# A decoder layer's last stage: GpSimd scales the probabilities before the factors of the third norm

## The diff under test

In GpSimd's program of the last stage, the block under `if real(s)` that multiplies the exponentials of tile s with their row weights is moved ahead of the block under `if real(p)` that makes the factors of the third norm of tile p. No instruction is added, removed or changed, and no other engine's program changes.

```diff
--- before.py
+++ after.py
@@ -1454,6 +1454,11 @@
                     pool.wait_ge(y_done, y + 2)
                     r = xr[:, y % RING, :]
                     pool.tensor_tensor(r, r, gbe[:, :], ALU.add).then_inc(yb_done, 1)
+                if real(s):
+                    pool.wait_ge(rw_done, s + 1)
+                    pool.tensor_tensor(ex[:, s % 4, :, :], ex[:, s % 4, :, :],
+                                       rw[:, s % 2, :].unsqueeze(2).to_broadcast([P, HEADS, KEYS]),
+                                       ALU.mult).then_inc(pr_done, 1)
                 if real(p):
                     q = p % 2
                     pool.wait_ge(va3_done, p + 1)
@@ -1463,11 +1468,6 @@
                     pool.wait_ge(rs3_done, p + 1)
                     pool.tensor_tensor(nb3[:, q:q + 1], nm3[:, q:q + 1], rs3[:, q:q + 1], ALU.mult)\
                         .then_inc(nb3_done, 1)
-                if real(s):
-                    pool.wait_ge(rw_done, s + 1)
-                    pool.tensor_tensor(ex[:, s % 4, :, :], ex[:, s % 4, :, :],
-                                       rw[:, s % 2, :].unsqueeze(2).to_broadcast([P, HEADS, KEYS]),
-                                       ALU.mult).then_inc(pr_done, 1)
                 if s == ROWS7_AT + SUBS - 1:
                     ln_factors(pool, ROWS7)
```

## The computation

```python
x = x + _L0_attn_ref(_layernorm(x), ...)     # gated convolution block, the first stages of the kernel
# cross attention: 4096 rows, 8 heads of 64, 64 keys for each batch
q, k, v = split(inputs_q @ Wq + bq), split(inputs_kv @ Wk + bk), split(inputs_kv @ Wv + bv)
scores = jnp.where(mask, q @ k.T * scale, -1e30)
probs = jax.nn.softmax(scores, axis=-1)
x = x + where(wipe, 0, probs @ v) @ Wo + bo
# routed layer, 8 experts that share We, at most 512 rows for each
h = _layernorm(x)                            # "the third norm"
probs = softmax(h @ Wg); best = argmax(probs); gate = max(probs)
kept = location of the row in its expert < 512        # a running count over all rows before
x = x + where(kept, gate * (h @ We + be), 0)
```

## The kernel as it stood

| | |
|---|---|
| time, median of 3 runs | 1290.57 us (1290.56 to 1291.93) |
| the profiled execution | 1292.91 us, its span 1290.8 us |
| TensorE busy | 1251.7 us, 97% of the span |
| VectorE, ScalarE, GpSimd busy | 60%, 46%, 41% |
| TensorE's waits for the scaled probabilities from 960 us on | 9.2 us, 7 times, longest 4.4 us |
| GpSimd's waits for the variance in that stretch | 70.6 us, 32 times, longest 6.7 us |
| TensorE busy, 1000 to 1020 us | 14.06 of 20 us |
| TensorE busy, 1020 to 1030 us | 9.83 of 10 us, mean granted clock 0.76 |
| TensorE busy, 1140 to 1220 us | 80.0 of 80 us, granted clock 1.00 |

### Its profile

One profiled execution on the slowest core, in us unless ns is written; L12 is line 12 of the kernel. 1 busy time (PEld: TensorE's weight loads), 2 busy tenths in 40 slices (PEclk: granted clock), 3 DMA queues, 4 the chain that ended last, 5 costly groups with the idle time before them and its releaser, 6 DMA issues. The chain is left out here.

```text
span 1290.8 us, 20161 instructions
## 1 busy us (share of the span) xinstructions
PE 1251.7 (97%) x6852; PEld 638.0 (49%) x6852; DVE 779.0 (60%) x1864; ACT 593.1 (46%) x1440; POOL 535.1 (41%) x509
## 2 busy tenths in 40 slices
PE   5999999999999999999999999999999899999997
PEld 1455455445545543554554455455454355445553
DVE  5866358535735752563585366358566677767776
ACT  5643244315324431542353253244347566667664
POOL 1424314513432450343144134324403478778774
PEclk8999999999999999999999999999999899999999
DMA  9700112103011210302121030114130344454332
GB/s 339 243 10 2 33 49 83 33 33 68 31 33 50 82 34 34 66 33 33 50 82 32 35 73 26 33 50 112 69 131 1 91 124 119 111 143 117 93 83 66
DMA packets 128004, 94.55 MB, mean 73 GB/s; under 512 B 105888, under 2 KB 106656, under 8 KB 123936
## 3 DMA queue, kind: packets, MB, share of 16 engines
q1 hardware_dynamic: 127040, 93.18, 25.4%
q10 hardware_dynamic: 864, 0.08, 0.0%
HBM read 44.48 MB, written 24.12 MB: 53 GB/s over the span
## 5 line engine op out<-in xcount | busy, mean ns | idle before, releaser
L70 PE MATMUL bank<-xT,in_w 128*128 128x512 f16 x512 | 194.9, 381 | 4.0 <-DVE work L925 2.6
L71 PE MATMUL bank<-xT,in_w 128*128 128x512 f16 x512 | 194.7, 380 | 0.0
L72 PE MATMUL bank<-xT,in_w 128*128 128x512 f16 x512 | 194.5, 380 | 0.0
L203 POOL TENSOR_TENSOR xn<-xn 128x512 f16<-128x512 f32 x60 | 69.3, 1160 | 159.2 <-ACT xn L199 159.2
L1105 POOL TENSOR_TENSOR hsum<-hsum,hh 128x512 f32<-128x512 f32 x48 | 61.1, 1272 | 164.6 <-DVE hh L960 164.6
L830 ACT ACTIVATE work<-bank 128x512 f16<-128x512 f32 x64 | 37.3, 582 | 161.0 <-PE bank L72 161.0
L852 ACT ACTIVATE hT<-hh 128x512 f16<-128x512 f32 x64 | 40.3, 630 | 142.6 <-DVE hh L960 142.6
L964 DVE SCALAR_TENSOR_TENSOR hT<-hh,hT 128x512 f16<-128x512 f32 x64 | 73.8, 1153 | 44.5 <-ACT hT L852 44.5
L70 PE MATMUL bank<-hT,conv_fc_w 128*128 128x512 f16 x256 | 97.0, 379 | 0.0
L71 PE MATMUL bank<-hT,conv_fc_w 128*128 128x512 f16 x256 | 97.0, 379 | 0.0
L72 PE MATMUL bank<-hT,conv_fc_w 128*128 128x512 f16 x256 | 97.0, 379 | 0.0
(11 more groups left out here) (264 smaller groups left out, 3166.5 us busy)
## 6 DMA issues: line engine op xcount, KB each, us to landing
xs<-in_x_dram SPq DMA_DIRECT2D x8, 1024.0 KB, 5.7
x_scratch<-xs SPq DMA_DIRECT2D x8, 1024.0 KB, 3.9
out_dram<-xs SPq DMA_DIRECT2D x32, 256.0 KB, 2.3
x2t_scratch<-mT SPq DMA_DIRECT2D x7, 1024.0 KB, 3.9
xs<-x_scratch SPq DMA_DIRECT2D x24, 256.0 KB, 3.1
xT<-x2t_scratch SPq DMA_DIRECT2D x4, 1024.0 KB, 5.2
x2T_odd<-x2t_scratch SPq DMA_DIRECT2D x3, 1024.0 KB, 5.4
stage<-in_fc_wT_dram SPq DMA_DIRECT2D x2, 1024.0 KB, 9.5
```

Of the source, the lines that this page charges most:

```text
L70: pe.matmul(out, l_hi, r_hi, start=start and n == 0, stop=False)
L71: pe.matmul(out, l_hi, r_lo, start=False, stop=False)
L72: mm = pe.matmul(out, l_lo, r_hi, start=False, stop=stop and n == last)
L203: eng.tensor_tensor(xhl[:, s % 2, 1, :], xf[:, s % 2, :], xhl[:, s % 2, 0, :], ALU.subtract)\
```

## Timing with the edit

Run time went down by 0.58%.

| | before | after |
|---|---|---|
| time, median | 1291.25 us (1290.56 to 1292.92, 4 runs) | 1284.30 us (1284.26 to 1284.54, 4 runs) |
| ratio after to before | | 0.9942, 95% interval 0.9930 to 0.9955 |
| span of the profiled execution | 1290.8 us | 1282.2 us |
| TensorE's waits for the scaled probabilities from 980 us on | 9.2 us, 7 times | none |

The change takes 6.95 us off by the medians. The spans of the two profiled executions differ by 8.6 us, but 1.8 us of that lies ahead of the stage that was changed, where the programs are the same: in the trace before, 8 matmuls near 512 us ran at the lower clock, in the trace after none did.

What follows compares the result with a forecast made beforehand. TensorE was taken to bound the last stage, with gains only where transposes wait for GpSimd's product. 1290.6 less 4.0 at the stage's start and 1.3 in steps 16 to 20 gave 1285.3 us, range 1282.0 to 1288.6.

Steps and rivals of the forecast that it cites:

- TensorE bounds the ordinary steps: Ordinary steps of the last stage: 8.56 us each with no gap on TensorE, so the earlier product gains 0.
- The factors slip by under 0.1 us: Ordinary steps on GpSimd: the 1.04 us product fits between weights at 1151.61 and variance at 1152.67; gain 0.
- the way to a slower kernel: Product beside VectorE's statistics delays the power by 0.55 us; some 28 steps lose 0.15 us: 1293.5 us; slower, chance 0.04.
- The start of the stage, booked at 4.0 us: Product ends near 1015.6, ending TensorE's 4.39 us idle; next transposes near 1026.4 instead of 1030.6; gain 4.0 us.
- some time at the lower clock: Behind the gap at the stage's start, 0.76 of the clock was granted; less such time expected, no separate size.
- the next limits: Stage start: products with the values wait for the residual ending at 1017.0, then the counting product for ScalarE's denominators.
- The transposes one step earlier: Stage start: their 1.72 us gap gives nothing of its own; ScalarE waits there for factors that come no sooner.
- Steps 16 to 20, booked at 1.3 us: Steps of 9.46 us with second-path rows normalised on ScalarE: 1.3 of 3.1 us return; counting product has 1.75 us slack.
- a ring: In the 9.46 us steps: runs over ScalarE, statistics and factors, without the product, and makes the step long.
- The end of the kernel, booked at 0: Kernel's end: its chain goes through power, factors and norm, not the product; gain 0.

## Afterwards

### Why the prediction was right, and where it was off

The prediction was 1285.3 us with a range of 1282.0 to 1288.6; 1284.3 was measured. It said faster by 5.3 us, from a kernel before of 1290.6 us; by the medians of four runs each, 1291.25 and 1284.30, it is 6.95 us, by the stretches of the last stage in the traces 6.8 us. Where the granted clock falls behind the pause near 1015 us that is left, the stretches give 6.1 us.

**The main cause.** The transposes of the probabilities on TensorE need the product of the exponentials and the row weights that GpSimd makes in the step before. In the kernel before, that product stood behind two small instructions for the third norm, which wait for a variance that VectorE has late: at the start of the stage the weights were ready at 1014.51 and the product started at 1019.07. TensorE waited 9.2 us in 7 waits for it. After the change it never waits for it. With the change made for the first 8 tiles alone the start of the stage was 4.0 us shorter and the rest as before; made for the other 24 alone, the start was as before and steps 9 to 22 were 1.9 us shorter. A spare product of 1 us behind the factors, which puts GpSimd's other work back to where it was, cost 0.5 us: that GpSimd is free sooner is not the reason. In all this a step is one period of the pipeline, from one tile's transposes to the next's, and the last stage has 41.

**TensorE bounds the ordinary steps, so nothing is won there.** Right. The 14 steps from 22 to 36 take 119.84 us in both traces, 8.56 each, though the product is done nearly 2 us sooner in each: in the kernel before it was done 0.46 us ahead of the transposes, in the changed one 2.29 us.

**The factors slip by under 0.1 us, since the product fits into GpSimd's idle time.** Right, and the slip is nil: the power starts 0.08 us behind the variance in both kernels. So the way to a slower kernel, a power delayed by 0.55 us in some 28 steps, did not come about. Nor did the product slow the statistics beside it: 0.69 us in both.

**The start of the stage, booked at 4.0 us.** Right in mechanism, 0.7 us too small. The prediction put the transposes of step 9 at 1026.4 instead of 1030.6. They came at 1024.52, which is 1026.3 counted as in the trace before, since the whole stage began 1.78 us sooner; but before they stood at 1031.00, and the difference of the two forecast times was 4.2 us already. The gain is 4.7 us where the granted clock stays at 1.00 and 4.0 us where it falls.

Of the 4.7 us, 3.6 are in the two stretches that end with the transposes of steps 7 and 8, where 3.4 us of idle time went, and 1.1 us come from the step behind them. There, before, the lower clock did the harm: for 4.7 us from 1020.17 on the matmuls stood 0.43 us apart instead of 0.216, which cost 2.3 us of a step of 10.83 us, with no idle time in it. Two rows of the kernel before:

```profile
1021.08 0.63 PE L70 MATMUL bank<-conv_fc_w,prT 128*128 128x512 f16 x1
1021.50 0.63 PE L71 MATMUL bank<-conv_fc_w,prT 128*128 128x512 f16 x1
```

In the changed kernel's trace the clock stayed at 1.00, and the step took 9.74 us, 1.2 us more than an ordinary one for its new waits. In the traces where it fell behind the shorter pause the step took 10.40 us. The prediction had some time at the lower clock taken off, without a number of its own.

Of the next limits the prediction named two. It had the products with the values wait for the residual, VectorE's sum that empties their bank of the tile before, until 1017.0. The residual ended there (1015.23 in the trace after), but no product waited for it: the transposes themselves waited 2.72 us for the instruction just ahead of the residual on VectorE, which reads their bank, and the products followed without a gap at 1015.38. So the engine was named rightly and the instruction was not. The second, the counting product waiting for ScalarE's denominators, is not seen here: they ended 0.31 us before it, at 1022.22, and the profile puts its 0.16 us of idle time down to no engine; it is seen in the long steps below. One not named, a transfer that ended 0.55 us late, was added. That the forecast of 1026.4 lies so near is in part luck, since the unnamed transfer and the clock that did not fall work against each other; with the clock fallen the transposes come 0.7 us later. Of 6.1 us of waits 2.7 + 0.55 came back as others. The transposes one step earlier, whose own gap of 1.7 us was said to give nothing of its own, did come 1.9 us sooner, and the time was taken up at once by the wait of 2.7 us for VectorE, whose work had not moved.

**Steps 16 to 20, booked at 1.3 us.** Right in mechanism, too small: 2.0 us. The prediction said that these steps of 9.46 us are a ring, a chain of waits that leads from ScalarE over the statistics and the factors back to ScalarE, that it does not hold the product, and that the counting product, which waits for ScalarE's denominators (the sums of the router's exponentials), takes over. Both showed: two steps are still 9.46 us after the change and one 8.93, where before one was 9.08 and four 9.46, and TensorE waits 0.21, 0.75 and 0.75 us there, 1.7 us in all, against 1.8 forecast. With ScalarE's two passes of steps 16 and 17 put into its own wait, the waits vanished and steps 9 to 22 took 1.94 us less again, with VectorE's extra work and GpSimd's slow power left in place. The term that was mis-sized is what these steps cost before: it was read as 3.1 us of idle time. By the distances between the transposes these steps cost 4.2 us. A wait costs about 0.2 us more than its idle time shows: the last matmul before it is drawn with its full 0.38 us, while matmuls follow each other every 0.216 us, and the transposes behind it take 0.66 us instead of 0.60. Read in the same way, 2.2 us are lost after the change, and 4.2 - 2.2 is the 2.0 measured.

**The end of the kernel, booked at 0.** Right: 24.38 us from the last of these transposes to the end, 24.50 before.

**What is left between runs.** The changed kernel's nine runs took 1283.9 to 1284.5 us seven times and 1286.5 to 1286.9 twice. Two pauses of TensorE, near 512 and near 1015 us, are the likely place: in some profiled executions, of kernels with the same program there, the granted clock falls behind them (0.83 over the 10 us from 510, in others 1.00). Behind the first, 7 or 8 matmuls 0.43 us apart cost 1.5 to 1.7 us, behind the second the step takes 10.40 instead of 9.71 us, 2.2 to 2.4 us together. No execution of the changed kernel with a fallen clock was profiled, so this is inferred. That spread is a third of the gain, and the kernel before has its own (1290.56 to 1292.92); a comparison by stretches is free of most of it.

### What to carry to other kernels

On an engine that works in program order, put the block whose input comes first ahead of the one that waits, above all when another engine waits for it: here swapping two blocks for 0.6% cost no instruction. Look for the gain not in the ordinary steps but where the pipeline fills and where extra work makes a step long, and ask which wait comes next and which clock the matmuls behind it get: here new waits of 5 us stood where 9.2 us had been. To size a stall, compare the distance between two recurring instructions with that of an undisturbed step; the idle time alone understates it.

### What the runs showed of the hardware that was not expected

The power on GpSimd, one element for each partition, takes 0.55 us in ordinary steps and 0.93 us in steps 17 to 20, in all kernels. In those steps VectorE runs a subtraction of two tensors from SBUF beside it. Two rows of the changed kernel:

```profile
1109.64 0.69 DVE L203 TENSOR_TENSOR xn<-xn 128x512 f16<-128x512 f32 x1
...
1109.80 0.93 POOL L1467 TENSOR_TENSOR rs<-va,mhalf 128x1 f32<-128x1 f32 x1
```

It ends at 1110.33; the power that starts at 1109.80 ends at 1110.73, 0.40 us behind it. The Trainium skill, page "SBUF — State Buffer", section "SBUF: two separate sides", says that VectorE and GpSimd share a pair of ports, which an instruction of VectorE with two SBUF inputs, against a GpSimd one that reads SBUF, holds as an exclusive lock. The trace fits: the four powers beside a subtraction take 0.93 us, those of the steps around them, without one, 0.55. But the same subtraction was beside all four, and no run here took it away. The statistics beside the product, with one input, are not slowed: 0.69 us with and without it.

The granted clock does not fall behind each pause of the same length. Near 512 us it stayed at 1.00 behind 2.22, 2.35 and 2.70 us of idle time and fell to the lower level, 1.2 GHz, behind 2.56 to 2.67 us in five other kernels, with matmuls then 0.43 us apart instead of 0.216. Near 1015 us 2.72 us of idle time stand in the changed kernel, which kept the clock, and in the one with two passes moved, which lost it. The Trainium skill, page "TensorE: Matmul & The Clock Gate", section "What's actually happening", says that the number of slow matmuls at a kernel's start varies from run to run of the same kernel. Here the same shows in the middle, behind a pause: none in three traces, 7 or 8 in five.
